# Which engine rounds y to its upper half: VectorE's casts moved to ScalarE in a fused pooling and FFN kernel

## The diff under test

ScalarE now makes every y_hi, in all sequences. For the even tile of a pair it does so right behind the pair's two silus; for the odd one at the head of the slot two later (i % 4 == 0), ahead of that slot's rescales. Before, it did so only for the even tiles of the first sequence. VectorE keeps the subtraction and waits for the copy alone.

```diff
@@ ScalarE
-            def y_hi_part(k):
-                act.wait_ge(silu_done, k + 1)
-                if k >= 2:
-                    act.wait_ge(fc2_done, k - 1)
-                copy(y_hi[k % 2][:], y_f[k % 2][:]).then_inc(yhi_even, 1)
+            def y_hi_part(b, k):
+                act.wait_ge(silu_done, b * NF + k + 1)
+                if k >= 2 or not is_first(b):
+                    act.wait_ge(fc2_done, b * NF + (k - 1))
+                copy(y_hi[k % 2][:], y_f[k % 2][:]).then_inc(yhi_done, 1)
...
                     ahead, k, c = fc1_slot(i)
+                    if i % 4 == 0:
+                        y_hi_part(b, i // 2 + 1)
                     if not (ahead and is_last(b)):
                         for t in (k, k + 1):
                             if c < ND - 1:
                                 rescale(b + ahead, t, c)
                             else:
                                 silu(b + ahead, t)
-                    if is_first(b) and c == ND - 1 and not ahead:
-                        y_hi_part(k)
+                        if c == ND - 1:
+                            y_hi_part(b + ahead, k)
...
-            y_hi_part(0)
+            y_hi_part(0, 0)
@@ VectorE
             def split_y(b, k):
-                dve.wait_ge(silu_done, b * NF + (k + 1))
-                if k >= 2 or not is_first(b):
-                    dve.wait_ge(fc2_done, b * NF + (k - 1))
-                if is_first(b) and k % 2 == 0:
-                    dve.wait_ge(yhi_even, k // 2 + 1)
-                else:
-                    v.tensor_copy(y_hi[k % 2][:], y_f[k % 2][:]).then_inc(yhi_done, 1)
-                    dve.wait_ge(yhi_done, (k + 1) // 2 if is_first(b) else b * NF + (k + 1) - NH)
+                dve.wait_ge(yhi_done, b * NF + k + 1)
                 v.tensor_tensor(y_lo[k % 2][:], y_f[k % 2][:], f32(y_hi[k % 2][:]), ALU.subtract).then_inc(split_done, 1)
```

More of the change, by code:

```diff
@@ L233, in build @@
         yhi_done = sem("yhi_done")
-        yhi_even = sem("yhi_even")
         split_done = sem("split_done")
```

## The program it belongs to

```python
h = (x - mu) * rsqrt(var + EPS) * ln_gamma + ln_beta     # x: the pooled rows
w1 = _dequant(fc1_q, fc1_scales, G)                      # 512 x 2048, groups of 128 rows
y = silu(hf @ w1 + fc1_bias)
w2 = _dequant(fc2_q, fc2_scales, G)                      # 2048 x 512
z = y @ w2 + fc2_bias
out = x + (pooled + 0.5 * z)
```

## The kernel as it stood

| what | value |
|---|---|
| time, median of 3 runs | 1396.38 us (1396.19 to 1396.42) |
| profiled execution's own time | 1397.07 us |
| its span | 1395.4 us |
| PE busy | 1362.2 us, 98% |
| DVE busy | 967.0 us, 69% |
| ACT busy | 895.6 us, 64% |
| POOL busy | 198.7 us, 14% |
| L904, DVE cast to y_hi, x248 | 120.5 us, mean 486 ns |
| L906, DVE subtraction to y_lo, x256 | 194.9 us, mean 761 ns |
| L600, ACT rescale of y_ps, x768 | 474.7 us, mean 656 ns |

### Its profile

The page is one execution under the profiler, slowest core; times in us unless marked ns, Lnnn a source line. Parts: engine busy times, 40 slices in busy tenths (PEclk is TensorE's granted clock), DMA queues, the critical chain, the costliest instruction groups (busy, mean ns, idle before and its releaser), DMA issues.

```text
span 1395.4 us, 20229 instructions
## 1 busy us (share of the span) xinstructions
PE 1362.2 (98%) x6243; PEld 1075.6 (77%) x6243; DVE 967.0 (69%) x1923; ACT 895.6 (64%) x1415; POOL 198.7 (14%) x156
## 2 busy tenths in 40 slices
PE   7889999999999999999999999999999999999999
PEld 5667877777877778777787877778777777877787
DVE  7788866767577675866767587675866767587522
ACT  4666666666566666666666566666666666566654
POOL 5011111001111101111001111101111001111100
PEclk9999999999999999999999999999999999999999
DMA  7821123031320313113031320313123031320100
GB/s 262 255 74 31 61 34 89 1 61 61 52 71 6 55 60 61 61 31 82 8 60 61 51 70 9 52 61 61 60 33 87 2 60 60 53 68 1 34 28 31
DMA packets 271437, 82.15 MB, mean 59 GB/s; under 512 B 247530, under 2 KB 248196, under 8 KB 270852
## 3 DMA queue, kind: packets, MB, share of 16 engines
q1 hardware_dynamic: 271232, 81.34, 24.2%
q10 hardware_dynamic: 132, 0.05, 0.0%
HBM read 49.86 MB, written 16.81 MB: 48 GB/s over the span
## 4 chain that ended last, share of the span: by engine, by line
PE 66%; SPq 16%; DVE 10%; issue 5%; DMA 3%; ACT 1%; ACTq 0%; DVEq 0%
PE y_ps L1110 12%; PE z_ps L1137 11%; PE y_ps L1111 11%; PE z_ps L1139 11%; PE z_ps L1138 11%; SPq L394 10%; SPq L349 6%; DMA h_cols<-scratch 2%; DVE h_rows L862 2%; DVE hT_lo L874 1%; PE a_ps L1020 1%; PE a_ps L1069 1%; PE a_ps L1071 1%; PE a_ps L1070 1%; PE a_ps L1021 1%
## 5 line engine op out<-in xcount | busy, mean ns | idle before, releaser
L600 ACT ACTIVATE y_ps<-y_ps,ratio 128x512 f32<-128x512 f32 x768 | 474.7, 656 | 342.0 <-PE y_ps L1111 340.3
L1110 PE MATMUL y_ps<-hT_hi,w 128*128 128x512 f32 x1016 | 403.1, 397 | 15.6 <-DVE hT_lo L874 8.9
L1137 PE MATMUL z_ps<-w_hi,y_hi 128*128 128x512 f32 x1024 | 409.4, 400 | 0.0
L1139 PE MATMUL z_ps<-w_hi,y_lo 128*128 128x512 f32 x1024 | 400.2, 391 | 0.0
L1138 PE MATMUL z_ps<-w_lo,y_hi 128*128 128x512 f32 x1024 | 400.1, 391 | 0.0
L1111 PE MATMUL y_ps<-hT_lo,w 128*128 128x512 f32 x1016 | 396.9, 391 | 0.0
L904 DVE CAST y_hi<-y_f 128x512 fp32r<-128x512 f32 x248 | 120.5, 486 | 263.9 <-ACT y_f L594 161.9
L1110 PEld LDWEIGHTS y_ps<-hT_hi,w 128*128 128x128 f32 x1016 | 191.3, 188 | 76.7 <-issue 13.9
L594 ACT ACTIVATE y_f<-y_ps,vec_cols,mant 128x512 f32<-128x512 f32 x256 | 185.2, 775 | 94.3 <-PE y_ps L1111 92.3
L1137 PEld LDWEIGHTS z_ps<-w_hi,y_hi 128*128 128x128 f32 x1024 | 192.9, 188 | 58.7 <-issue 19.4
L1138 PEld LDWEIGHTS z_ps<-w_lo,y_hi 128*128 128x128 f32 x1024 | 192.8, 188 | 42.7 <-issue 3.6
(11 more groups left out here) (199 smaller groups left out, 1106.5 us busy)
## 6 DMA issues: line engine op xcount, KB each, us to landing
x<-in_x_dram SPq DMA_DIRECT2D x64, 256.0 KB, 3.3
out_dram<-x SPq DMA_DIRECT2D x64, 256.0 KB, 2.1
x_cols<-in_x_dram SPq DMA_DIRECT2D x240, 64.0 KB, 2.2
h_cols<-scratch SPq DMA_DIRECT2D x224, 64.0 KB, 2.1
fc_codes<-in_L_ffn_fc_q_dram SPq DMA_DIRECT2D x8, 1024.0 KB, 14.3
fc_scaled<-in_L_ffn_fc_scales_dram SPq DMA_DIRECT2D x4, 1024.0 KB, 17.2
e<-powers_dram SPq DMA_DIRECT2D x3, 1024.0 KB, 17.4
h_rows<-powers_dram SPq DMA_DIRECT2D x1, 1024.0 KB, 12.2
```

What stands on the lines that cost most here:

```text
L600: nc.scalar.activation(y_ps[k % 2][:], y_ps[k % 2][:], ACT.Copy, scale=ratio[:, c * NF + k:c * NF + k + 1]).then_inc(scaled, 1)
L1110: mm(o, w, hT_hi[:, c, :], start=(c == 0), stop=False, skip_group_check=True)
L1137: mm(z_ps[r][:], y_hi[k % 2][:, rows], w2_hi[:, k, :], start=(k == 0), stop=False)
L1139: last = mm(z_ps[r][:], y_lo[k % 2][:, rows], w2_hi[:, k, :], start=False, stop=(k == NF - 1))
```

## A guess before measuring

The prediction took TensorE to bound the kernel where the change acts. It added 14 x 0.27 = 3.8 us at the boundaries to 1396.4 us, with nothing taken back: 1400.2 us, range 1396.8 to 1403.2 us.

## Measured

Run time went up by 0.68%.

The changed kernel takes 1404.99 us by the median of 4 executions (1404.64 to 1407.67), the kernel before, beside it, 1396.29 us (1393.89 to 1396.42). The ratio is 1.0068 with a 95% interval of 1.0055 to 1.0081, so the change costs 8.7 us by the medians and 7.7 to 11.3 us by the interval. The forecast was slower, by 3.8 us, with a range that ended at 1403.2 us.

A forecast was written before the change was run, and what follows sets the result against it.

The forecast's parts named there:

- TensorE bounds the kernel, and VectorE's relief is worth nothing in ordinary slots: Ordinary slots: TensorE's matmuls run back to back; VectorE's subtraction need only be ready two slots later, so its relief gains nothing.
- The copy of the last odd tile (15) makes TensorE 0.27 us later at each boundary: Sequence boundary: copy behind ScalarE's affine starts the subtraction at 729.18, not 728.91; hT_lo and TensorE follow; 14 x 0.27 = 3.8 us.
- ScalarE's rescale made TensorE wait only once, so ScalarE has room for another copy in ordinary slots: Ordinary slots: TensorE waited once, 1.4 us, for the rescale of y_ps, so an added 0.626 us ScalarE copy fits.
- The first wait of a boundary hangs on the h_cols transfers, whose issue starts from TensorE's own work, and stays: Sequence boundary: first hT_lo wait follows transposes behind the h_cols transfers and does not change.
- Nothing is taken back: Whole kernel: no gain offsets the 3.8 us added to 1396.4 us.
- The shift of about 1 us in VectorE's first weight preparation: Start of the first sequence: VectorE's weight preparation shifts by about 1 us, taken to fit its slack.
- The forecast's rival: Boundaries: VectorE, freed of two casts, reaches both hT tiles 0.15 us sooner; 4.2 us less, 1392.2 us; faster by over 0.2%: chance 0.08.

## Afterwards

### Why the prediction was wrong

The main cause of the measured outcome: a change that moves work between two engines of which neither is the bottleneck cost 0.84 us a sequence, since three of its 16 copies a sequence come at places with no slack. That of tile 5, at the head of slot 8, stands in ScalarE's order ahead of a rescale that TensorE needs next. Those of tiles 10 (behind the silus of slot 18) and 15 (head of slot 28) make VectorE's subtraction late, and with it what stands behind it: the normalise that SyncE's queue waits for, and hT_lo, for which TensorE waits. With these three alone given back to VectorE the period of a sequence fell from 84.57 to 83.61 us and the kernel ran at 0.9974 of the time of before (0.9964 to 0.9983); with three others given back it stayed, at 84.63 us and 1.0060 (1.0042 to 1.0077).

Point by point:

- **TensorE bounds the kernel, and VectorE's relief is worth nothing in ordinary slots: right but for one place.** With 117 us less busy time on VectorE no ordinary slot became faster. But VectorE's run at the end of a sequence had no idle time, and a late start of TensorE behind it, 0.28 us with the slower matmul that follows, is gone after the change. The list of waits did not show it; it shows in the starts of the matmuls.
- **The copy of the last odd tile (15) makes TensorE 0.27 us later at each boundary: mechanism right, size a little high.** ScalarE's copy behind its affine came late to VectorE's subtraction, and hT_lo and TensorE with it. TensorE's late start grew by 0.20 us, and with this copy given back alone the period fell by 0.18 us. The term was 3.8 us and is 2.5 to 2.8 us (14 x 0.18 to 0.20). Most of the excess is the step from one engine to the other, taken as about 0.1 us without a row behind it; from the copy's end to the subtraction's start it measured 0.03 us.
- **ScalarE's rescale made TensorE wait only once, so ScalarE has room for another copy in ordinary slots: this step failed, and it is the largest.** That nobody waits says nothing of how near the wait is. In slot 8 the rescale comes behind a table load of 1.28 us and three exponentials, and TensorE was already late by 0.06 us behind it, below what the list of waits shows. The copy of tile 5, which adds 0.53 us ahead of that rescale, came out as 0.52 us of TensorE, in each of 14 sequences: 7.3 us, the largest term. With this copy alone given back to VectorE the kernel took 1398.05 us, 1.0009 of before (0.9997 to 1.0020). With the copy left on ScalarE but put behind the slot's rescales, it took 1399.17 us, 1.0020 (1.0010 to 1.0030), and TensorE's late start was gone as well.
- **The first wait of a boundary hangs on the h_cols transfers, whose issue starts from TensorE's own work, and stays: this step failed too.** The issue of the h_cols transfers has two conditions, the end of the x_cols issues and VectorE's normalise. Before, the normalise ended at 709.54 us and the x_cols issues at 709.83, so only the issues showed; the normalise was ahead of them by no more than 0.29 us. The copy of tile 10, which stands behind both silus, made the normalise 0.74 us later against the silus, and 0.37 us of it came through. It costs 0.30 us a sequence in the mean, and 0.32 us with that copy alone given back, where the queue's gap went from 0.49 back to 0.12 us.
- **Nothing is taken back: wrong by little.** The relief at the end of a sequence gives 0.28 us, and the copy at the head of slot 0, which comes ahead of the rescales and so delays the coefficient copy, takes 0.10 us in the mean at the projection's fourth step. This pair was read from the two traces and not isolated by a run of its own.

The shift of about 1 us in VectorE's first weight preparation, taken to fit its slack, cost nothing that shows: TensorE's wait for w was 5.2 us before and 4.6 us after.

So the forecast had one of the three main costs: 0.27 us against 0.52 + 0.30 + 0.20 + 0.10 - 0.28 = 0.84 us a sequence. The direction held since the costs that it left out had the same sign as the one it had, which is luck and no merit of its sum. The forecast's rival, VectorE ahead of its waits at both hT tiles, did not come: both late starts grew.

### What to carry to other kernels

A move between engines is priced slot by slot, in the order of the engine that receives the work and in that of the engine that now waits for it: for each place, what stands right behind it, and by how much that was early. A zero in the list of waits is no slack; read it as the distance from the releaser's end to the waiter's start, above all next to rare work such as table loads and exponentials, and follow every wait that has two conditions on both. And where a copy isn't needed for two slots, put it behind the instruction that the bottleneck needs next.

### What the runs showed of the hardware

- A switch of ScalarE's function cost 1.31 us here: the rescales end at 677.03, the load of 1.28 us starts at 677.05, and the exponential behind it at 678.34. The Trainium skill (ScalarE: Activation LUTs, What ACT_TABLE_LOAD costs) has about 1283 ns for the load, with which the trace agrees, and a drain of about 1380 ns on top, which this stretch doesn't show; the measurement decides.
- The same VectorE cast took 0.43 us in most slots and 0.89 us at the end of a sequence (652.24), the subtraction behind it 1.66 instead of 0.69 us. GpSimd was adding b2h to x from 649.53 to 655.98 us at the time. The subtraction that makes part_lo took 0.68 us before, where it began at 655.95, and 1.22 us after, where it began at 656.48 and GpSimd was at work until 657.15. That the two engines share a read port of SBUF, which a VectorE instruction can hold alone, stands in the Trainium skill (Perfetto Trace Analysis, Optimizing Scalar/DVE Operations); these rows agree with it, but whether it is the cause was not tested.
- TensorE's granted clock fell from 2.4 to 1.2 GHz several times early in the trace before: in its mean over 10 us it was 0.90 and 0.93 from 0 to 20 us, 0.83 from 40 to 50 us, 0.82 and 0.83 from 80 to 100 us and 0.83 from 130 to 140 us, where TensorE had been busy for 7.88 us of the 10 us ahead. In the first 150 us of the trace after it fell from 80 to 100 us alone (0.73 and 0.93). With what each 10 us lack to 1.00 added up, the trace before lost 8.6 us in this part and the trace after 3.4 us. The steady state of the trace after began 3.1 us earlier, and that is why periods were compared beside the times.
